# Attention steps: VectorE's order of masks, values and keys, transposes by head group, and the output product between them

### Which function is being tuned?

```python
def split(t):                       # 16 heads of 16
    return t.reshape(b, -1, h, dk).transpose(0, 2, 1, 3)
Q, K, V = split(q @ Wq + bq), split(k @ Wk + bk), split(v @ Wv + bv)
scores = jnp.einsum('bhqd,bhkd->bhqk', Q, K) / jnp.sqrt(dk)
scores = jnp.where(mask, scores, -jnp.inf)         # 257 keys
attn = jax.nn.softmax(scores, axis=-1)
ctx = jnp.einsum('bhqk,bhkd->bhqd', attn, V)
...
x = x + (ctx.transpose(0, 2, 1, 3).reshape(b, -1, d) @ Wo + bo)
```

### Which lines change?

On TensorE the transposes go group by group, both key tiles of a group together, and the first two groups wait for the first half of the normalisation alone; the output product moves between the transposes of the two batches. GpSimd does both batches' normalisation before it prepares the next queries. VectorE moves out the second batch's values after its second mask instead of its third, and the first key unit after the third instead of the fourth; the fourth mask and the output's second part (`dve_o`) then come before the second reciprocal. The residual addition `dve_x` goes between the two probability copies.

```diff
         def pe_transposes(pe, n, b):
-            pe.wait_ge(S["norm_ready"], n * 4 + b * 2 + 2)
             pe.wait_ge(S["masked"], n * 8 + 6 + 2 * b)
-            for kt in range(2):
-                for i in range(4):
+            for i in range(4):
+                if i % 2 == 0:
+                    pe.wait_ge(S["norm_ready"], n * 4 + b * 2 + i // 2 + 1)
+                for kt in range(2):
                     last = nc.tensor.transpose(sc[2 * b + kt][:, i * P:(i + 1) * P], prob[:, b, i, kt * P:(kt + 1) * P],
                                                c["ident"][:, :])
-                last.then_inc(S["t_ready"], 1)
+                    if i == 3:
+                        last.then_inc(S["t_ready"], 1)
@@ pe_step
             if not final:
                 pe_k(pe, n + 1, 1 - par)
+            pe_transposes(pe, n, 0)
             if not first and par == 0:
                 pe_out(pe, n // 2 - 1 if isinstance(n, int) else turn[0])
-            pe_transposes(pe, n, 0)
             pe_transposes(pe, n, 1)
@@ pool_step
-            pool_norm(pool, n, 0)
+            for b in range(2):
+                pool_norm(pool, n, b)
             if more:
                 for b in range(2):
                     pool_q(pool, n + 1, b)
-            pool_norm(pool, n, 1)
@@ dve_step
             dve_inv(dve, n, 0, 1)
-            dve_mask_max(dve, n, 1, (0, 1, 2))
+            dve_mask_max(dve, n, 1, (0, 1))
             dve_v(dve, n, par, 1)
-            dve_mask_max(dve, n, 1, (3,))
+            dve_mask_max(dve, n, 1, (2,))
             dve_inv(dve, n, 1, 0)
             if k_next:
                 dve_k(dve, n + 1)
+            dve_mask_max(dve, n, 1, (3,))
+            if not first:
+                dve_o(dve, ch, n - 1, 1 - par, 1)
             dve_inv(dve, n, 1, 1)
             if not first:
-                dve_o(dve, ch, n - 1, 1 - par, 1)
                 dve_p_blk(dve, n - 1, 1 - par)
             if before is not None:
                 for part in range(3):
                     dve_stats(dve, ch, before, part)
+            dve_p_last(dve, n)
+            dve_pT(dve, n, 0)
             if tile is not None:
                 dve_x(dve, tile)
-            dve_p_last(dve, n)
-            dve_pT(dve, n, 0)
             dve_pT(dve, n, 1)
```

### Where does the old version spend its time?

How to read it: one execution, slowest core, us unless ns; L and a number is a source line. 1 busy time by engine, 2 the same in 40 slices (tenths; PEclk the granted TensorE clock), 3 DMA queues, 4 the chain that set the end, 5 groups by cost and what they waited for, 6 DMA issues and landing times. The chain is left out here.

```text
span 1619.1 us, 46836 instructions
## 1 busy us (share of the span) xinstructions
PE 1543.0 (95%) x15440; PEld 1329.0 (82%) x15440; DVE 1116.7 (69%) x3950; ACT 825.1 (51%) x2005; POOL 724.3 (45%) x729
## 2 busy tenths in 40 slices
PE   6899999999999999999689898989999999999998
PEld 5788888888888888888578686868888888888887
DVE  7477777777777777777689795488656555565555
ACT  4676666666676666666467612731333333333332
POOL 2365666656666666666321345232323333333332
PEclk9999999999999999999889898999999999999999
DMA  5211111111111111111100001000000000000003
GB/s 177 69 56 42 55 42 54 54 43 55 42 54 42 55 42 54 54 42 42 49 2 1 1 1 31 11 10 1 20 10 10 19 10 10 10 17 12 0 0 104
DMA packets 38991, 56.93 MB, mean 35 GB/s; under 512 B 5728, under 2 KB 20064, under 8 KB 38944
## 3 DMA queue, kind: packets, MB, share of 16 engines
q1 hardware_dynamic: 37136, 54.88, 11.5%
q10 hardware_dynamic: 1808, 1.45, 0.3%
HBM read 50.02 MB, written 6.29 MB: 35 GB/s over the span
## 5 line engine op out<-in xcount | busy, mean ns | idle before, releaser
L1498 POOL TENSOR_TENSOR ex_h_lo<-ex_h,ex_h_hi 128x512 fp32r<-128x512 f32 x128 | 167.4, 1308 | 381.9 <-ACT ex_h_hi L1430 381.9
L626 ACT ACTIVATE at_prob<-at_prob,at_least 128x257 f32<-128x257 f32 x512 | 255.9, 502 | 151.4 <-DVE at_least L728 146.7
L665 POOL TENSOR_TENSOR at_prob<-at_prob,at_inv 128x514 f32<-128x514 f32 x256 | 261.8, 1044 | 65.6 <-DVE at_inv L736 65.6
L1564 DVE SCALAR_TENSOR_TENSOR g_x_tok<-ex_yp,e_weight,g_x_tok 128x256 f32 (+1 forms) x512 | 212.8, 477 | 104.2 <-PE ex_yp L82 104.0
L659 POOL TENSOR_TENSOR c_ctx_lo<-c_ctx_raw,c_ctx_hi 128x1028 fp32r<-128x1028 f32 x63 | 150.9, 2395 | 204.2 <-ACT c_ctx_hi L618 204.2
L728 DVE CUSTOM_DVE_ANT_0 at_prob<-at_sc,c_mask_add 128x257 f32<-128x257 f32 x512 | 194.6, 422 | 0.1
L1430 ACT ACTIVATE ex_h_hi<-ex_h 128x512 fp32r<-128x512 f32 x128 | 80.8, 632 | 190.0 <-DVE ex_h L1557 190.0
L80 PE MATMUL at_pj<-c_wh,c_ctx_hi 128*128 128x256 f32 x512 | 162.4, 317 | 0.0
L80 PE MATMUL at_pj<-c_ctx_hi,c_wh 128*128 128x258 f32 (+1 forms) x512 | 158.3, 309 | 3.4 <-PEq L122 3.4
L80 PE MATMUL ex_yp<-ex_w_hi,ex_h_hi 128*128 128x256 f32 x544 | 154.2, 284 | 5.2 <-issue 2.7
L82 PE MATMUL ex_yp<-ex_w_lo,ex_h_hi 128*128 128x256 f32 x544 | 153.9, 283 | 0.0
(11 more groups left out here) (249 smaller groups left out, 3975.4 us busy)
## 6 DMA issues: line engine op xcount, KB each, us to landing
c_ctx_raw<-in_ctxT SPq DMA_DIRECT2D x64, 514.0 KB, 3.9
e_w_raw<-in_w_exp SPq DMA_DIRECT2D x17, 384.0 KB, 3.1
g_x_tok<-in_x SPq DMA_DIRECT2D x8, 512.0 KB, 10.8
out<-g_x_tok SPq DMA_DIRECT2D x8, 512.0 KB, 2.9
vw<-f_vw_sb SPq DMA_DIRECT2D x32, 64.0 KB, 1.7
at_vw<-vw SPq DMA_DIRECT2D x128, 16.0 KB, 1.6
rec_conv<-in_W_in SPq DMA_DIRECT2D x2, 512.0 KB, 4.3
r_w_out<-in_W_out SPq DMA_DIRECT2D x1, 512.0 KB, 3.9
```

Of the source, the lines that this page charges most:

```text
L626: nc.scalar.activation(prob[:, b, g, :], prob[:, b, g, :], ACT.Exp, bias=least[b][:, g:g + 1], scale=-1.0, accum_out=total[b][:, g:g + 1]) ...
L665: nc.gpsimd.tensor_tensor(prob[:, b, 2 * h:2 * h + 2, :], prob[:, b, 2 * h:2 * h + 2, :], inv[b][:, 2 * h:2 * h + 2].unsqueeze(2).to_broad ...
L1498: nc.gpsimd.tensor_tensor(h_lo[slot][:, :], h[ipar][:, :], h_hi[slot][:, :].bitcast(F32), ALU.subtract).then_inc(S["h_lo_ready"], 1)
L1564: last = nc.vector.scalar_tensor_tensor(out=xt, in0=yp[ipar][:, t, :], scalar=c["weight"][:, bass.ds(ti, 1), bass.ds(e, 1)].rearrange("p a ...
```

### What were the times without the change?

| | before |
|---|---|
| time, median of 3 (us) | 1618.31 (1617.89 to 1618.68) |
| the profiled execution: its time / its span (us) | 1620.87 / 1619.1 |
| TensorE matmul busy, share of the span | 1543.0 us, 95% |
| VectorE busy | 1116.7 us, 69% |
| ScalarE busy | 825.1 us, 51% |
| GpSimd busy | 724.3 us, 45% |
| mean granted TensorE clock | 0.982 |

### Did it help?

Faster: a run takes 1.2% less time than it did.

The changed kernel took 1598.89 us (median of 4 runs, 1596.94 to 1603.81) against 1618.49 us: a ratio of 0.9877, 95% interval 0.9848 to 0.9906. The time forecast was 1597 us, with a range of 1588 to 1609.

A forecast was written before the change was run, and what follows sets the result against it. TensorE's work plus its standstills was taken to bound attention's steps. Gains of 0.6 us (even) and 0.14 us (odd), 0.74 us times 31, make 23 us off 1618.49, less a little for unseen stops: 1597 us, range 1588 to 1609.

The forecast's parts named there:

- The even step gains 0.6 us: Attention's even step: first-group transposes fill the wait before the output product, 0.4 us, and key units save about 0.22 us.
- The key units restart because VectorE frees their banks late: Key units, each step: VectorE's earlier copies free both banks in time, so the restarts go, about 0.22 us per step.
- The later last mask costs the odd step something: Odd step: normalisation ends later, near 407.0, but four second transposes no longer wait for it; 0.14 us gained.
- The summed term for two steps: Attention loop: the even step's 0.6 us and the odd step's 0.14 us, together 0.74 us, times 31.
- That VectorE's order is part of the gain: VectorE: copying second values and first key unit one mask earlier frees both key banks, about 0.22 us per step.
- The way to the other side: Odd step loses about 0.5 us, even gains only 0.4, keys still restarting: 1621 us; slower by over 0.2%: chance 0.08.
- stops not seen: Attention loop: a little of the 23 us gain held back for stops the forecast does not see.

### Why was the prediction right?

The main cause of the 1.2% gain: in every even step TensorE stood still before the output product, because the product came straight behind the key projections and waited for a block (`at_p_blk`) that VectorE had not written yet; it started 0.52 us after the last key matmul, where 0.12 us is the usual spacing. With the first batch's transposes between them that stop is gone. Moving the product alone into the unchanged kernel gave 15 of the 20 us (0.48 us in each of 31 even steps; 1607.93 us beside 1622.63 for the kernel before); putting it back in the changed kernel took all of them away (1624.86 us beside the same 1622.63). The other 5 us can be had in two ways, which do not add up: with VectorE's old order, the transposes that start by halves of the normalisation (together with GpSimd's new order) gain 0.19 us in each odd step; with its new order nearly all of the gain beyond the product's stands in the even step instead, 0.16 us. The forecast of 1597 us was met by 1598.89 us.

An odd or an even step's stretch is the time from the scores of its second batch to the next step's first scores; before, 7.98 and 9.59 us.

- *The even step gains 0.6 us, 0.4 by filling the stop and 0.2 at the key units.* Measured 0.64 us. The stop was worth 0.48: the product's matmuls had also taken 0.08 us longer behind their wait than they take in a stream. The key units, with VectorE's new order, gave the other 0.16 (an even stretch of 8.95 us with that order; 9.11 with VectorE's old order and all else changed, and 9.11 with the product's move alone).
- *The key units restart because VectorE frees their banks late, 0.22 us per step.* Right in kind, a little less in size: in the odd step the first batch's transposes, which follow the keys, started 4.25 us after the second scores instead of 4.44, that is 0.19 us; the even step gained 0.16. The third unit's first matmul took 0.28 us after the change instead of 0.39, the fourth's 0.32 in the odd step and 0.36 in the even one instead of 0.38, so a rest of the fourth unit's stop is left. The Trainium skill, on the page "TensorE: Matmul & The Clock Gate" in "Step-by-step: what each phase is for", says that a matmul in a stream hides its drain behind the next one and an isolated one cannot. The rows agree with that overlap in a stream: there a matmul's row is 0.28 us long and the next one starts 0.12 us after it. Why the first matmul behind a stop has the longer row is not shown.
- *The later last mask costs the odd step something, but the early start of four transposes more than covers it: 0.14 us gained.* This term was mis-sized: 0.02 us gained. The forecast had the second reciprocal 0.55 us later than before and the normalisation ending 0.28 us later; they came 0.62 and 0.37 us later (the end 5.78 us after the second scores instead of 5.41), and the last four transposes stood still for 0.26 us. With VectorE's old order in the changed kernel the odd stretch was 7.79 us, so the new order costs the odd step 0.17 us, as much as it gives the even one (0.16). The summed term for two steps, forecast as 0.74 us, was 0.66.
- *That VectorE's order is part of the gain.* This was wrong in effect, although its parts were seen. The earlier copies shorten the keys by 0.16 to 0.19 us in each step, and the later mask takes that back in the odd one through the normalisation. With VectorE's order of before and all else changed the kernel took 1600.35 us, 0.9861 of the kernel before, where the change as a whole came to 0.9877: no difference. What the order won at one end of the odd step it lost at the other.
- *The way to the other side, a normalisation later by a further 0.6 us.* It was later by 0.1 us than forecast and not more. The start by groups is what keeps a later normalisation from costing more: with all eight transposes of a batch waiting for both halves the odd stretch was 8.31 us instead of 7.96, and the kernel took 1613.08 us (0.9944 of the kernel before).

That the time came within 2 us is in part luck. The even step gained 0.04 us more than forecast and the odd one 0.12 us less, and the forecast had kept back 1 to 2 us of its sum of 23 us for stops not seen.

GpSimd's new order, both normalisations before the next queries, was not tried by itself. Before, the queries stood in a time when GpSimd had to wait for the reciprocal anyway (in an odd step they ended at 404.29 us and the next normalisation began at 404.68); after, they come last and end at 396.56 us, 1.4 us before the scores that use them. So the traces put neither a cost nor a gain on it, but a part in the 0.19 us of the odd step is not ruled out.

### What carries over to other kernels?

On an engine that issues nearly without a break, look for a short stop that comes back in every turn of the loop, and move into it work of that engine whose inputs have long been ready; here 0.9 us of transposes covered a stop of 0.4 us and its restart. The Trainium skill's page "Perfetto Trace Analysis", in "Optimization Strategy", says that the same gap repeating on the engine that should be saturated can mean too little SBUF or PSUM for the next tile (buffer count, tile sizes); here such a gap, 0.40 us in every even step, went by the order of work alone, with the same buffers (1607.93 us instead of 1622.63), so read what the waiting instruction waits for first. And when an order is changed on a helper engine, follow both the transfer that comes earlier and the one that it pushes back: in this loop the one gave 0.16 us in the even step and the other cost 0.17 us in the odd one.

### What was not expected of the hardware?

A stop cost more than the time in it. Behind a stop the second matmul started 0.22 us after the first once (0.12 is the usual spacing): in the kernel before, the third key unit's first matmul started at 404.22 us and the next one here:

```profile
404.44 0.28 PE L81 MATMUL at_pj<-c_ctx_hi,c_wl 128*128 128x256 f32 x1
```

And the output product took 1.37 us to the next transposes behind a wait, against 1.29 in the stream, so a stop that the trace shows as 0.40 us was worth 0.48 us when it was removed. What the engine does in that time is not shown.
